# First self attention: maxima's operands padded to 64 rows, joins by other instructions, part of the front moved into iteration one

**Trace summary.** The page is one execution under the profiler, slowest core; times in us unless marked ns, Lnnn a source line. Parts: engine busy times, 40 slices in busy tenths (PEclk is TensorE's granted clock), DMA queues, the critical chain, the costliest instruction groups (busy, mean ns, idle before and its releaser), DMA issues. The chain is left out here.

```text
span 2060.0 us, 29797 instructions
## 1 busy us (share of the span) xinstructions
PE 1859.6 (90%) x10124; PEld 1122.1 (54%) x10124; DVE 1241.1 (60%) x2205; ACT 795.9 (39%) x1313; POOL 873.4 (42%) x766
## 2 busy tenths in 40 slices
PE   3799999999999999997999998999689986898799
PEld 2444444444444444445755576887344433665678
DVE  5567777777776677763456634344788862687501
ACT  3134344444444343442244413231166673344340
POOL 1156666656666566665022220021146655265110
PEclk9699999999999999999999999999599998999899
DMA  1000000000000000004000001101434431000001
GB/s 52 6 3 6 4 7 0 8 0 3 5 3 5 3 5 3 1 1 116 23 1 1 1 1 39 26 22 20 71 65 84 81 57 28 8 1 1 29 16 41
DMA packets 49440, 43.69 MB, mean 21 GB/s; under 512 B 17920, under 2 KB 44060, under 8 KB 49343
## 3 DMA queue, kind: packets, MB, share of 16 engines
q1 hardware_dynamic: 44991, 35.86, 7.8%
q0 software_dynamic: 4352, 6.56, 1.5%
HBM read 22.84 MB, written 2.24 MB: 12 GB/s over the span
## 5 line engine op out<-in xcount | busy, mean ns | idle before, releaser
L1206 POOL TENSOR_TENSOR x<-x,sa_p_buf 128x1024 f32<-128x1024 f32 x192 | 456.7, 2378 | 202.5 <-ACT sa_p_buf L1037 194.9
L1037 ACT ACTIVATE sa_p_buf<-sa_score 128x512 f32<-128x512 f32 x512 | 278.1, 595 | 417.2 <-PE sa_score L966 417.2
L1115 DVE TENSOR_REDUCE sa_mx<-sa_front 128x1 f32<-128x512 f32 x512 | 329.5, 686 | 152.2 <-PE sa_front L916 151.8
L979 PE MATMUL sa_out<-sa_p_buf,sa_v_buf 128*64 128x512 f32 x1024 | 249.8, 609 | 0.0
L528 ACT ACTIVATE sa_p_buf<-sa_score 128x1024 f32<-128x1024 f32 (+1 forms) x160 | 141.1, 938 | 87.3 <-PE sa_score L476 87.2
L1693 POOL TENSOR_TENSOR x<-x,bias_out 128x1024 f32<-128x1024 f32 x24 | 55.8, 2350 | 275.4 <-POOLq L1878 151.9
L342 DVE TENSOR_REDUCE sa_mx<-sa_front 128x1 f32<-128x512 f32 (+1 forms) x256 | 156.0, 651 | 24.7 <-PE sa_front L283 21.6
L916 PE MATMUL sa_front<-sa_k_hi,sa_q_hi 64*128 64x512 f32 x512 | 132.3, 512 | 37.1 <-DVE sa_mx L1115 35.6
L1206 POOL TENSOR_TENSOR x<-sa_p_buf 128x1024 f32<-128x1024 f32 x32 | 75.5, 2360 | 165.6 <-ACT sa_p_buf L1037 165.6
L916 PEld LDWEIGHTS sa_front<-sa_k_hi,sa_q_hi 64*128 64x128 f32 x512 | 49.6, 188 | 173.4 <-issue 72.0
L1582 POOL TENSOR_TENSOR ca_probs<-ca_s_sb,ca_inv 128x616 f32<-128x616 f32 x64 | 78.0, 1219 | 127.4 <-DVE ca_inv L1516 127.4
(11 more groups left out here) (188 smaller groups left out, 3407.0 us busy)
## 6 DMA issues: line engine op xcount, KB each, us to landing
x<-in_x SPq DMA_DIRECT2D x8, 512.0 KB, 7.7
sa_q_stack<-sa_hi SPq DMA_DIRECT2D x64, 64.0 KB, 2.3
sa_k_stack<-sa_hi SPq DMA_DIRECT2D x64, 64.0 KB, 2.4
ff_w<-in_L_xattn_ff_w SPq DMA_DIRECT2D x16, 128.0 KB, 2.1
sa_k_top<-sa_hi POOLq DMA_DIRECT2D x32, 64.0 KB, 2.7
sa_q_top<-sa_hi POOLq DMA_DIRECT2D x32, 64.0 KB, 2.6
sa_q_stack<-sa_lo SPq DMA_DIRECT2D x32, 64.0 KB, 2.4
sa_k_stack<-sa_lo SPq DMA_DIRECT2D x32, 64.0 KB, 2.4
```

The lines of the kernel that those rows point to most:

```text
L979: mm = pe.matmul(out_ps[64 * j:64 * j + 64, :], v_buf[:, b, kt, 64 * j:64 * j + 64], p_buf[:, s % NPB, j, :], start=(kt == 0), stop=(kt == ...
L1037: nc.scalar.activation(p_buf[:, s % NPB, j, :], score_ps[n % NSCORE][:], ACT.Exp, scale=SCALE).then_inc(exp_done, 1)
L1115: dve.tensor_reduce(mx[:, b, j, qt, half:half + 1], front_ps[bank(item, j)][:], AX.X, ALU.max).then_inc(drained, 1)
L1206: nc.gpsimd.tensor_tensor(acc[:, h], prev, cur, ALU.add).then_inc(added, 1)
```

**Timings so far.**

- median of 3 runs: 2062.12 us (2057.51 to 2070.81)
- profiled execution: 2061.71 us, span 2060.0 us
- PE, DVE, ACT, POOL busy in the span: 90%, 60%, 39%, 42%
- 84.3 to 940 us (the 16 iterations): busy PE, DVE, ACT, POOL: 833.37, 589.56, 353.27, 527.03 of 855.70 us
- granted clock there: 0.98
- 299 to 352.5 us (one iteration): busy PE, DVE: 52.46, 38.40 of 53.50 us
- granted clock at 60 to 70, 70 to 80, 80 to 90, 90 to 100, 100 to 130, 130 to 160 us: 0.50, 0.84, 0.50, 0.90, 1.00, 0.89
- waits of PE L916 for VectorE's reductions (L1115), 100 to 900 us: 22.3 us in 20 waits

**Reference program.**

```python
h = _layernorm(x, ln1_g, ln1_b)
q = (h @ wq).reshape(B, S, N_HEADS, D_HEAD)
k = (h @ wk).reshape(B, T, N_HEADS, D_HEAD)
v = (h @ wv).reshape(B, T, N_HEADS, D_HEAD)
attn = jnp.einsum('bihd,bjhd->bhij', q, k) * D_HEAD ** (-0.5)
attn = jax.nn.softmax(attn, axis=-1)
out = jnp.einsum('bhij,bjhd->bihd', attn, v).reshape(B, S, D_ATTN)
x = out @ wo + bo + x
...
```

**Patch.** The fourth pair of matmuls of a step takes 64 rows in place of 2: `one_rows` and `m_rows` are set to zero outside of the two rows that count. The join of the maxima writes its parts straight into `m_parts` (one instruction fewer), and its maximum, like two other operations of two operands, is written as `scalar_tensor_tensor`. Five items `m` (queries 4 to 7 with the first key half, and query 4 with the second) leave the front and are done in iteration one, by a table of their own, `lanes_first`; its second transpose comes in unit 3 in place of unit 1.

```diff
--- before.py
+++ after.py
@@ -659,6 +659,7 @@
     QH = QT // HALVES
     PIECE = HALF // 4
     CHUNKS = NT // HALF
+    LOWEST = -3.0e38
 
     lanes = {
         0: [("c", ("m", 5, 1)), ("c", ("m", 6, 1)), ("n", ("k", 0))],
@@ -670,11 +671,26 @@
         6: [("n", ("m", 4, 0)), ("n", ("m", 5, 0)), ("n", ("t", 0))],
         7: [("n", ("m", 6, 0)), ("n", ("m", 7, 0)), ("n", ("m", 4, 1)), ("n", ("v", 1))],
     }
+    lanes_first = {
+        0: [("c", ("m", 4, 0)), ("c", ("m", 5, 0)), ("n", ("k", 0))],
+        1: [("c", ("m", 6, 0)), ("c", ("m", 7, 0)), ("c", ("m", 4, 1)), ("n", ("q", 0))],
+        2: [("c", ("m", 5, 1)), ("c", ("m", 6, 1)), ("c", ("m", 7, 1)), ("n", ("k", 1))],
+        3: [("n", ("m", 0, 0)), ("n", ("m", 1, 0)), ("c", ("t", 1)), ("n", ("q", 1))],
+        4: [("n", ("m", 2, 0)), ("n", ("m", 3, 0)), ("n", ("m", 0, 1)), ("n", ("v", 0))],
+        5: [("n", ("m", 1, 1)), ("n", ("m", 2, 1)), ("n", ("m", 3, 1)), ("c", ("den", 0))],
+        6: lanes[6],
+        7: lanes[7],
+    }
     OFFSET = {"p": -1, "c": 0, "n": 1}
     first_front = [("k", 0), ("q", 0), ("k", 1), ("m", 0, 0), ("m", 1, 0), ("m", 2, 0), ("m", 3, 0), ("m", 0, 1), ("m", 1, 1),
-                   ("m", 2, 1), ("m", 3, 1), ("q", 1), ("t", 0), ("v", 0), ("v", 1), ("m", 4, 0), ("m", 5, 0), ("m", 6, 0),
-                   ("m", 7, 0), ("m", 4, 1)]
-    assert sorted(first_front) == sorted(item for u in range(UNITS) for who, item in lanes[u] if who == "n")
+                   ("m", 2, 1), ("m", 3, 1), ("q", 1), ("t", 0), ("v", 0), ("v", 1)]
+    items = {item for u in range(UNITS) for _, item in lanes[u]}
+    assert items - {("den", 0), ("den", 1)} == set(first_front) | {item for u in range(UNITS) for who, item in lanes_first[u]
+                                                                  if who == "c" and item[0] != "den"}
+
+    def lanes_of(g, b):
+
+        return lanes_first if isinstance(g, int) and (g, b) == (0, 0) else lanes
 
     def places():
 
@@ -686,7 +702,8 @@
                     n += 1
         order = [(0, item) for item in first_front]
         for i in range(2 * NG):
-            order += [(i + OFFSET[who], item) for u in range(UNITS) for who, item in lanes[u]
+            table = lanes_of(*divmod(i, B))
+            order += [(i + OFFSET[who], item) for u in range(UNITS) for who, item in table[u]
                       if 0 <= i + OFFSET[who] < 2 * NG]
         order.append((2 * NG - 1, ("den", 1)))
         filled, drained, taken, free, last = {}, {}, {}, {}, {}
@@ -749,7 +766,8 @@
 
     def owned(u, g, b, kinds):
 
-        return [(owner(who, g, b), item) for who, item in lanes[u] if item[0] in kinds and owner(who, g, b) is not None]
+        return [(owner(who, g, b), item) for who, item in lanes_of(g, b)[u]
+                if item[0] in kinds and owner(who, g, b) is not None]
 
     def sums(s):
 
@@ -789,15 +807,14 @@
         w_hi, w_lo = [sb(n, [P, 2, KD, P], F32R) for n in ("w_hi", "w_lo")]
         mx = sb("mx", [P, 2, G, QT, 2])
         m_row = sb("m_row", [P, G, QH])
-        m_hi = sb("m_hi", [P, G, QH], F32R)
-        m_parts = sb("m_parts", [P, G, 2, QH])
+        m_parts = sb("m_parts", [P, G, 2, QH], F32R)
         m_turned = sb("m_turned", [2 * G * QH, P], F32R)
 
         front_ps = [ps(f"front{i}", [P, HALF]) for i in range(NBANK)]
         score_ps = [ps(f"score{i}", [P, HALF]) for i in range(NSCORE)]
         out_ps = ps("out", [P, HALF])
 
-        ones_set = sem("ones_set")
+        ones_set, cleared = sem("ones_set"), sem("cleared")
         wqk_in, wv_in = sem("wqk_in"), sem("wv_in")
         w_high, w_split = sem("w_high"), sem("w_split")
         h_high, h_low, h_low_late = sem("h_high"), sem("h_low"), sem("h_low_late")
@@ -839,6 +856,8 @@
                     sp.dma_start(wv[:], cols(w["v"], g)).then_inc(wv_in, DMA)
 
                 def maxima(g, b, h):
+                    if is_first(g, b) and h == 0:
+                        sp.wait_ge(cleared, 1)
                     sp.wait_ge(drained, drained_count(g, b, ("t", h)))
                     for j in range(G):
                         r, row = j * 2 * QH, j * dh
@@ -918,7 +937,7 @@
 
                 def turn(g, b, item):
                     pe.wait_ge(m_step, lin(g, b, HALVES * MSTEP, MSTEP * (item[1] + 1)))
-                    parts = m_parts[:].rearrange("p g s t -> p (g s t)")
+                    parts = m_parts[:].bitcast(F32).rearrange("p g s t -> p (g s t)")
                     pe.transpose(front_ps[bank(item)][0:2 * G * QH, 0:P], parts, ident[:]).then_inc(front_full, 1)
 
                 def denominators(g, b, item):
@@ -947,7 +966,7 @@
                     h, kt = divmod(s, KT)
                     if s == 0:
                         if is_first(g, b):
-                            pe.wait_ge(ones_set, 1)
+                            pe.wait_ge(ones_set, 2)
                         pe.wait_ge(drained, drained_count(g, b, ("q", 1)))
                     if kt == 0:
                         pe.wait_ge(max_in, lin(g, b, DMA * G * HALVES, DMA * G * (h + 1)))
@@ -962,7 +981,7 @@
                             pe.matmul(score_ps[(s * G + j) % NSCORE][:], ks[r, b, keys], qs[r, b, queries], start=(part == 0),
                                       stop=False, skip_group_check=True)
                     for j in range(G):
-                        r = slice(dh * j, dh * j + 2)
+                        r = slice(dh * j, dh * j + dh)
                         pe.matmul(score_ps[(s * G + j) % NSCORE][:], one_rows[r, :], m_rows[r, b, queries], start=False,
                                   stop=True, skip_group_check=True).then_inc(score_full, 1)
 
@@ -1050,12 +1069,19 @@
                     nc.scalar.activation(recip[:, h, :], front_ps[bank(("den", h))][:], ACT.Identity).then_inc(den_taken, 1)
 
                 def front():
-                    nc.scalar.activation(one_rows[:].rearrange("p (r n) -> p r n", r=2),
-                                         ones[:].unsqueeze(1).to_broadcast((P, 2, 64)), ACT.Identity).then_inc(ones_set, 1)
                     split_h(0)
                     split_w(0)
                     for c in range(1, CHUNKS):
                         split_h(c)
+                    nc.scalar.activation(one_rows[:].rearrange("p (r n) -> p r n", r=2),
+                                         ones[:].unsqueeze(1).to_broadcast((P, 2, 64)), ACT.Identity,
+                                         scale=0.0).then_inc(ones_set, 1)
+                    act.wait_ge(ones_set, 1)
+                    for j in range(G):
+                        r = slice(dh * j, dh * j + 2)
+                        ins = nc.scalar.activation(one_rows[r, :].rearrange("p (r n) -> p r n", r=2),
+                                                   ones[r, :].unsqueeze(1).to_broadcast((2, 2, 64)), ACT.Identity)
+                    ins.then_inc(ones_set, 1)
                     for item in first_front:
                         high(0, 0, item)
 
@@ -1084,7 +1110,8 @@
             def _(dve):
                 def split_w(g):
                     dve.wait_ge(w_high, g + 1)
-                    dve.tensor_tensor(w_lo[:], wqk[:], w_hi[:].bitcast(F32), ALU.subtract).then_inc(w_split, 1)
+                    dve.scalar_tensor_tensor(out=w_lo[:], in0=wqk[:], scalar=1.0, in1=w_hi[:].bitcast(F32), op0=ALU.mult,
+                                             op1=ALU.subtract).then_inc(w_split, 1)
 
                 def split_h(c):
                     dve.wait_ge(h_high, c + 1)
@@ -1127,13 +1154,13 @@
                     at = slice(h * QH, (h + 1) * QH)
                     done = HALVES * MSTEP
                     dve.wait_ge(drained, count)
-                    dve.tensor_tensor(m_row[:], mx[:, b, :, at, 0], mx[:, b, :, at, 1], ALU.max).then_inc(m_step, 1)
+                    dve.scalar_tensor_tensor(out=m_row[:], in0=mx[:, b, :, at, 0], scalar=LOWEST, in1=mx[:, b, :, at, 1],
+                                             op0=ALU.max, op1=ALU.max).then_inc(m_step, 1)
                     dve.wait_ge(m_step, lin(g, b, done, MSTEP * h + 1))
-                    dve.tensor_scalar(m_hi[:], m_row[:], -1.0, None, ALU.mult).then_inc(m_step, 1)
+                    dve.tensor_scalar(m_parts[:, :, 0, :], m_row[:], -1.0, None, ALU.mult).then_inc(m_step, 1)
                     dve.wait_ge(m_step, lin(g, b, done, MSTEP * h + 2))
-                    dve.tensor_copy(m_parts[:, :, 0, :], m_hi[:].bitcast(F32))
                     dve.scalar_tensor_tensor(out=m_parts[:, :, 1, :], in0=m_row[:], scalar=-1.0,
-                                             in1=m_hi[:].bitcast(F32), op0=ALU.mult,
+                                             in1=m_parts[:, :, 0, :].bitcast(F32), op0=ALU.mult,
                                              op1=ALU.subtract).then_inc(m_step, 1)
 
                 def invert(g, b, h, piece):
@@ -1147,7 +1174,8 @@
                     dve.wait_ge(inverted, lin(g, b, 4 * HALVES, 4 * (h + 1)))
```

(4 more changed lines are left out.)

**Outcome.** The kernel now needs 2.7% less time.

The changed kernel takes 2005.76 us (median of 4 runs, 2004.18 to 2010.5) against 2059.82 us for the kernel before in the same comparison: ratio 0.9733, 95% interval 0.9691 to 0.9775. The profiled execution took 2007.0 us, with a span of 2005.3 us. That is 54 us less, where 87 were forecast.

A forecast was written before the change was run, and what follows sets the result against it. The prediction took TensorE to bound the iterations, busy in 833 of 856 us. Its gains, 64 (padding) + 13 (join) + 10 (moved maxima) = 87 us, gave 1975 us, range 1948 to 2008.

The forecast's parts named there:

- the padding: Scores' matmuls: 64 rows everywhere avoid row-count changes, saving 4.9 us an iteration, 78 us in all, 64 after a deduction.
- the shorter join: Join of the maxima: short each time, so most of 22 us of TensorE waits for reductions go, 13 us.
- the moved maxima: Front's last five maxima: moving them removes about 9 us, costs iteration one 2, clock staying up adds 3: 10 us.
- a deduction for VectorE in the last unit: Last unit: VectorE's 6.3 us against TensorE's 5.9, and front banks running out, take 14 us off over 16 iterations.
- The other part of the step's estimate: A unit's second step, followed by 128-row work: it loses one row-count change, 0.2 us, which padding would save.
- The step that failed: Join: its 1.89 and 2.23 us instructions would become short as scalar_tensor_tensor, which took 0.15 beside GpSimd's additions; 13 us.
- The way to a slower kernel: Iterations: fuller matmuls draw clock 0.89, some 770 us grow by 95, to 2070 us; slower by over 1%: chance 0.02.

**Why the prediction held in direction and range, and where it missed.**

The forecast was 1975 us with a range of 1948 to 2008; 2005.76 us lies in it, 31 us above the likeliest case. It summed three gains: 64 us from the padding, 13 from the shorter join, 10 from the moved maxima.

- **The main cause is the padding of the fourth pair of matmuls from 2 to 64 rows.** With it alone the kernel took 2012.27 us against 2064.39, 52 us less, where the whole change gave 54. The mechanism was right: between pairs of 64 rows weight loads follow every 0.23 us, but the two changes of the row count around a pair with 2 rows cost 0.41 us together, and the stretch from the third pair's load to the load behind the next item fell from 1.10 to 0.81 us. The Trainium skill says under "TensorEngine Tiling (Array Packing)", Key Properties: "Changing tiling mode (not just tile) drains the TensorE". The trace fits it by these numbers, if a pair of 2 rows among pairs of 64 is such a change of mode, which no run shows directly.
- **Its size was off by 12 us.** The padding was put at 4.9 us an iteration at full, and at 4.0 (64 us in all) after a deduction for VectorE in the last unit; measured were 3.23 (54.42 to 51.19), of which some 0.4 are the clock, which had been at 0.50 for two short spells in the trace of the kernel before and was not in that of the padded one. Two things held it back. In a step followed by a maxima item the next load waits, by the trace, for a reduction to free a front bank, so 0.29 us came in place of 0.41: TensorE's loads waited for reductions 114 times in the changed kernel, 18 times before. And units 6 and 7, where VectorE already ran almost without a break, gained next to nothing. In the iteration traced, units 1 to 5 (of 5.8 to 7.2 us each) became 0.35 to 0.49 us shorter, unit 6 went from 6.29 to 6.27 and unit 7 from 8.70 to 8.59. With a join that doesn't wait in both kernels, and the clock at 1.00 in both, the iteration is 52.32 us with 2 rows and 48.88 padded: the padding is then worth 3.44 us, still not 4.9. The other part of the step's estimate, 0.2 us where work with 128 rows follows, came true (0.75 to 0.56 us).
- **The deduction's reason was wrong.** It named the last unit, and took 6.3 us of VectorE (three maxima, two inversions, a copy) against 5.9 of TensorE for the reason. With a join that doesn't wait, the last unit takes 7.3 us (317.19 to 324.47), nearly all of it TensorE's own work, and TensorE's waits there fell to a few tenths although VectorE's three maxima and two inversions stayed.
- **The step that failed is the join.** The prediction said that GpSimd's additions were the reason for instructions of 1.89 and 2.23 us, and then that `scalar_tensor_tensor` would be short, since one had taken 0.15 us beside them. With the new forms alone the kernel took 2065.26 us against 2064.39, ratio 1.0003, and the join still had instances of 1.88 and 2.22 us. The short instance was no evidence for the form: it came right after an instruction that had just waited an addition out, in the gap before the next one. All 31 instances of it in the iterations before took 152 to 164 ns; with the copy ahead of it dropped, the same step took up to 2276 ns in the changed kernel. In the changed kernel the first long instruction ends at 322.34 and the last at 324.81 us, and the two additions beside them at about 322.4 and 324.79.
- **What the join's waits cost was underrated.** They were put at 13 us. With three reductions in the join, each reading one operand (the low part of the maximum is left out, and the sign moved to the rows of ones), the changed kernel fell to 1973.39 us, 32 less, and the kernel before to 2030.61 from 2062.5, also 32 less. With GpSimd's additions cut to 8 of 512 columns (the rest of the sums is left out) and the join left as the change has it, the join's instructions took 0.17 us on average and the kernel 1969.96 us. So the waits for GpSimd cost some 2.1 us an iteration, with or without the padding, and the change left them in place. Not all of it is the join: the low part of the weights, made in every second iteration, waited for GpSimd too (2149 ns, 772 with the join of reductions), and by an estimate from the iterations with and without it some 9 of the 32 us in the changed kernel go with it. Nor is all of it waiting in the kernel before, where 0.4 us an iteration is the clock.
- **The 31 us between forecast and measurement** are, then, 13 for a join that brought nothing, 12 for the padding, 2 for the moved maxima, 2 in the last iteration, and a rest within the intervals. That 1973.39 us with the join of reductions is so near the forecast 1975 is luck: there the join brought 32 us in place of 13, and the padding alone 52 in place of 64.
- The Trainium skill has the rule under "SBUF — State Buffer", Who interferes with whom: an instruction of VectorE with two inputs in SBUF contends with a GpSimd instruction that reads SBUF, `copy` and `tensor_scalar` can contend too when their operands meet certain conditions, and `tensor_reduce` never does on this chip. The runs agree on each: for 128 x 8 elements `scalar_tensor_tensor` took 1.95 and 2.23 us, `tensor_scalar` up to 2.30, `copy` up to 2.28, and each of the three reductions 0.16 to 0.17 us on average over 31 instances.
- **The moved maxima** were put at 10 us and gave 8 alone (2056.38 against 2064.39). The scores began 9 us earlier and at full clock, as said; iteration one gave a little back in waits for reductions of up to 1.7 us, and with this part alone the clock fell in it again, to 0.83 from 90 to 100 us and 0.94 from 100 to 130.
- **The last iteration gave some back.** There TensorE has no maxima to make, GpSimd's chain of 14 additions sets the end, and its wait grew from 2.26 to 4.56 us. The sum had no term for it.
- The way to a slower kernel, a lower granted clock from fuller matmuls, didn't come: the clock was 1.00 over 76 to 890 us, 0.98 in the iterations before. Why the kernel before had its two spells at 0.50 isn't shown: they came behind waits for reductions, but the padded kernels had waits as long and no such spell.

The three parts (padding, moved maxima, instruction forms), each alone, add up to 59 us (52.1 + 8.0 - 0.9) against 54 together; the difference is within the intervals.

**What to carry to other kernels.**

Before a wait is put down to be cured by another form of instruction, look at instances of that form while the other engine is in the middle of its own instruction; one short instance beside it may have slipped into a gap. Tiny instructions of VectorE on the path, here of 8 elements in a partition, can each wait out a whole 2.4 us addition of GpSimd, and writing them as reductions that read one operand each was worth three fifths of the big change (32 us against 52), a part of it because a larger instruction behind them came at a better moment. And keep the row count of matmuls that follow each other the same, with zero rows if need be, but count the gain only in units where the engine that empties the banks can follow.

**What the runs showed that had not been expected.**

- `scalar_tensor_tensor` waits for GpSimd like `tensor_tensor`: written so, the low part of the weights took 2149 ns on average in the iterations, 2263 before, and 665 with short additions on GpSimd.
- `reciprocal` on 128 x 128 in place was never held by GpSimd's additions: 894 to 953 ns in all of its 128 instances before.
- Gains of the join and of the padding add without loss: the period fell by 3.23 us (padding), 2.10 (join) and 5.54 (both, with the moved maxima and the other forms, which leave the period alone).
- A clock that drops for a few microseconds is part of such a comparison: at 0.98 in place of 1.00 in the iterations it made some 0.4 us of either gain.
